# Output biases of two cross attentions: added to the residual rows by GpSimd in place of two TensorE products per batch

## What was changed

The columns of the two biases leave the split operands (`a_bo`, `w_bo`; the operand array is also no longer rounded up to 1024 columns), and the biases come in f32, the same in all 128 partitions, behind the small constants. The two bias matmuls go from both projections. GpSimd adds the bias to the `X` rows of a whole group, once the norm of that group has read them. VectorE waits for that at the first residual of a group, and steps the counter `passed` (`settle`).

```diff
-    ("a_q", D), ("a_k", D), ("a_v", D), ("a_o", D), ("a_bo", D),
+    ("a_q", D), ("a_k", D), ("a_v", D), ("a_o", D),
-NSPLIT = -(-_n // CH) * CH
-FIRST_COLS = [(OFF["a_q"], 5 * D), (0, CH)]
+NSPLIT = -(-_n // 16) * 16
+FIRST_COLS = [(OFF["a_q"], 4 * D), (0, CH)]
-NSMALL = len(SMALL) - 1 + E0 * FC
+NSMALL = len(SMALL) - 1 + E0 * FC + 2 * D
...
 # narrow attention, TensorE
-                if latent:
-                    mm = product(pe, pO[:, :D], (oh[:], ol[:]), W.of("m_o", 0, D))
-                else:
-                    product(pe, pO[:, :D], (oh[:], ol[:]), W.of("a_o", 0, D), last=False)
-                    bh, bl = W.of("a_bo", 0, D)
-                    pe.matmul(pO[:, :D], c["row0"][:], bh, start=False, stop=False)
-                    mm = pe.matmul(pO[:, :D], c["row0"][:], bl, start=False, stop=True)
-                mm.then_inc(wo_ready, 1)
+                product(pe, pO[:, :D], (oh[:], ol[:]), W.of(f"{tag}_o", 0, D)).then_inc(wo_ready, 1)
...
 # narrow attention, VectorE, residual(g, b)
                 dve.wait_ge(wo_ready, lin(g, GB, b + 1))
+                if not latent and b == 0:
+                    dve.wait_ge(biased, lin(g, 1, 1))
+                    settle(dve, c)
...
 # narrow attention, GpSimd
+                def add_bias(g):
+                    n = bass.ds(lin(g, GB), GB)
+                    pool.wait_ge(x_norm, lin(g, GB, GB))
+                    settle(pool, c)
+                    pool.tensor_tensor(X[:, n, :], X[:, n, :], c["bias"](0), ALU.add).then_inc(biased, 1)
+
                 rows((None, 0))
+                add_bias((None, 0))
                 rows((None, 1))
+                add_bias((None, 1))
                 def ahead(g, p, nxt, nxt2):
                     if nxt2:
                         rows(shift(g, 2))
+                        add_bias(shift(g, 2))
...
 # wide attention, TensorE
                 for k in range(HB):
-                    product(pe, pY[:, :D], (oh[:, b % 2, k, :], ol[:, b % 2, k, :]), W.of("w_o", k * D, D),
-                            first=k == 0, last=False)
-                bh, bl = W.of("w_bo", 0, D)
-                pe.matmul(pY[:, :D], c["row0"][:], bh, start=False, stop=False)
-                pe.matmul(pY[:, :D], c["row0"][:], bl, start=False, stop=True).then_inc(wo_ready, 1)
+                    mm = product(pe, pY[:, :D], (oh[:, b % 2, k, :], ol[:, b % 2, k, :]), W.of("w_o", k * D, D),
+                                 first=k == 0, last=k == HB - 1)
+                mm.then_inc(wo_ready, 1)
...
 # wide attention, VectorE, residual(g, b)
                 dve.wait_ge(wo_ready, lin(g, GB, b + 1))
+                if b == 0:
+                    dve.wait_ge(biased, lin(g, 1, 1))
+                    settle(dve, c)
...
 # wide attention, GpSimd, step(g, p, b, nxt, nxt2); add_bias as above, with c["bias"](1)
                 if b == 1 and nxt2:
                     rows(shift(g, 2))
+                if b == 3 and nxt2:
+                    add_bias(shift(g, 2))
                 if count:
                     route.send(pool, away, first, count)
...
 # wide attention, GpSimd, begin()
                 rows((None, 1))
+                add_bias((None, 0))
+                add_bias((None, 1))
...
+            "bias": lambda k: small[:, NSMALL - (2 - k) * D:][:, :D].rearrange("p (o d) -> p o d", o=1).to_broadcast([P, GB, D]),
```

More of the change, by code:

```diff
@@ L41 @@
     ("ctx", NB * KC),
-    ("a_q", D), ("a_k", D), ("a_v", D), ("a_o", D), ("a_bo", D),
+    ("a_q", D), ("a_k", D), ("a_v", D), ("a_o", D),
     ("m_q", D), ("m_qs", D), ("m_kv", LAT), ("m_k", D), ("m_ks", D), ("m_v", D), ("m_o", D),
-    ("w_q", WHID), ("w_k", WHID), ("w_v", WHID), ("w_o", WHID), ("w_bo", D),
+    ("w_q", WHID), ("w_k", WHID), ("w_v", WHID), ("w_o", WHID),
     ("gate", E0), ("gate_b", E0), ("router", E1), ("b2", E0 * D),
@@ L266, in narrow_attention @@
         oh_done, ol_done, wo_ready, res_done = sem("oh_done"), sem("ol_done"), sem("wo_ready"), sem("res_done")
-        own = sem("own")
+        own, biased = sem("own"), sem("biased")
         block = ctx.enter_context(nc.Block())
@@ L1403, in wide_attention @@
         s_ready, neg, exp_done = sem("s_ready"), sem("neg"), sem("exp_done")
+        biased = sem("biased")
         rec_done, shared, w_turned, w_kept = sem("rec_done"), sem("shared"), sem("w_turned"), sem("w_kept")
@@ L1823, in step, with add_bias @@
                     rows(shift(g, 2))
+                if b == 3 and nxt2:
+                    add_bias(shift(g, 2))
                 if count:
                     route.send(pool, away, first, count)
+            def add_bias(g):
+                n = bass.ds(lin(g, GB), GB)
+                pool.wait_ge(x_norm, lin(g, GB, GB))
+                settle(pool, c)
+                pool.tensor_tensor(X[:, n, :], X[:, n, :], c["bias"](1), ALU.add).then_inc(biased, 1)
             def begin():
@@ L2893, in lay_out @@
         "a_q": a["L0_xattn_Wq"][:, perm_q], "a_k": a["L0_xattn_Wk"][:, perm_k], "a_v": a["L0_xattn_Wv"],
-        "a_o": a["L0_xattn_Wo"], "a_bo": row(a["L0_xattn_bo"]),
+        "a_o": a["L0_xattn_Wo"],
         "m_q": a["L0_ffn_Wq"].T[:, perm_q], "m_qs": a["L0_ffn_Wq"].T[:, swap_q], "m_kv": a["L0_ffn_Wdkv"].T,
@@ L2898, in lay_out @@
         "w_q": a["L1_xattn_Wq"], "w_k": a["L1_xattn_Wk"], "w_v": a["L1_xattn_Wv"],
-        "w_o": a["L1_xattn_Wo"].reshape(FC, P, D).transpose(1, 0, 2).reshape(P, -1), "w_bo": row(a["L1_xattn_bo"]),
+        "w_o": a["L1_xattn_Wo"].reshape(FC, P, D).transpose(1, 0, 2).reshape(P, -1),
         "gate": a["L0_ffn_gate_w"].T, "gate_b": row(a["L0_ffn_gate_b"]), "router": a["L1_ffn_router_w"].T,
@@ L2911, in lay_out @@
         small[:len(v), SM_OFF[name]] = v
-    small[:, SM_OFF["b1"]:] = a["L0_ffn_b1"].reshape(E0 * FC, P).T
+    small[:, NSMALL - 2 * D:] = np.concatenate([a["L0_xattn_bo"], a["L1_xattn_bo"]])[None]
+    small[:, SM_OFF["b1"]:NSMALL - 2 * D] = a["L0_ffn_b1"].reshape(E0 * FC, P).T
     return {"x": a["x"], "split": split, "late": np.ascontiguousarray(late), "small": small}
```

## The computation

```python
x = x + _L0_xattn_ref(_layernorm(x), ctx, ctx, ...)   # 16 heads of 8: concat @ Wo + bo
x = x + _L0_ffn_ref(_layernorm(x), ...)               # latent attention, then a mixture of 4 experts
x = x + _L1_xattn_ref(_layernorm(x), ctx, ...)        # 8 heads of 64: out @ Wo + bo
x = x + _L1_ffn_ref(_layernorm(x), ...)               # the best 2 of 8 experts
```

## The kernel as it stood

| what | value |
|---|---|
| time, median of 3 runs | 1807.85 us (1806.37 to 1810.48) |
| the profiled execution: own time / span | 1809.71 us / 1807.7 us |
| bias products of the narrow attention, first to last start | 50.9 to 374.7 us |
| bias products of the wide attention, first to last start | 1154.0 to 1500.7 us |
| GpSimd, `w_weights` scaling 128x616, 64 times | 78.0 us busy, 1219 ns each |

### Profiler output for the unedited kernel

One profiled execution on the slowest core, in us unless ns is written; L12 is line 12 of the kernel. 1 busy time (PEld: TensorE's weight loads), 2 busy tenths in 40 slices (PEclk: granted clock), 3 DMA queues, 4 the chain that ended last, 5 costly groups with the idle time before them and its releaser, 6 DMA issues. The chain is left out here.

```text
span 1807.7 us, 61900 instructions
## 1 busy us (share of the span) xinstructions
PE 1482.1 (82%) x22193; PEld 1098.8 (61%) x22194; DVE 1330.6 (74%) x3725; ACT 1185.1 (66%) x3016; POOL 735.3 (41%) x784
## 2 busy tenths in 40 slices
PE   3999999947999999997785995888888875799990
PEld 1666666625666666665443884566666654677880
DVE  4887788747999999975774664688888875566665
ACT  1776666723655555555774994798888873677770
POOL 1000000022333333321674554236766765766661
PEclk9999999957999999998998997799999987999995
DMA  3222122100100110010554222323333312232228
GB/s 93 64 60 63 57 64 64 32 10 28 38 32 26 37 37 29 29 37 18 214 211 151 78 75 82 102 82 100 105 107 100 93 49 63 80 108 86 75 69 279
DMA packets 127575, 141.29 MB, mean 78 GB/s; under 512 B 19251, under 2 KB 112182, under 8 KB 124880
## 3 DMA queue, kind: packets, MB, share of 16 engines
q1 hardware_dynamic: 105424, 108.12, 20.1%
q0 software_dynamic: 12928, 25.60, 4.1%
q10 hardware_dynamic: 8992, 4.47, 0.8%
HBM read 63.62 MB, written 53.14 MB: 65 GB/s over the span
## 5 line engine op out<-in xcount | busy, mean ns | idle before, releaser
L2681 POOL DMA_INDIRECT e_back<-e_out_rows,e_G x142 | 150.4, 1059 | 72.6 <-issue 49.8
L1587 ACT ACTIVATE w_weights<-w_pS,w_ng 128x77 f32<-128x77 f32 x512 | 158.6, 352 | 26.6 <-DVE w_ng L1699 25.6
L583 ACT ACTIVATE m_PT<-m_pS 128x1024 f32<-128x1024 f32 x128 | 130.5, 1020 | 59.8 <-PE m_pS L453 58.7
L583 ACT ACTIVATE a_PT<-a_pS 77x1024 f32<-77x1024 f32 x128 | 130.6, 1020 | 48.4 <-PE a_pS L453 47.6
L734 DVE TENSOR_REDUCE m_mx<-m_pM 128x8 f32<-128x1024 f32 x128 | 155.6, 1216 | 5.9 <-PE m_pM L424 4.7
L1218 POOL DMA_INDIRECT e_rows<-re_R,re_index x128 | 132.3, 1034 | 66.5 <-issue 44.8
L2702 DVE TENSOR_TENSOR e_gl<-e_g,e_gh 128x512 f16<-128x512 f32 x142 | 98.2, 692 | 58.8 <-ACT e_g L2657 55.4
L856 POOL TENSOR_SCALAR a_var<-a_aggr 128x4 f32<-128x4 f32 x16 | 3.1, 193 | 290.7 <-DVE a_aggr L658 290.7
L1810 POOL TENSOR_TENSOR w_weights<-w_weights,w_rec 128x616 f32<-128x616 f32 x64 | 78.0, 1219 | 102.7 <-DVE w_rec L1704 102.0
L1587 ACT ACTIVATION_READ_ACCUMULATOR w_weights<-w_pS,w_ng 128x1 f32 x512 | 119.5, 233 | 0.0
L2654 ACT ACTIVATE e_gh<-e_pU 128x512 f16<-128x512 f32 x142 | 84.9, 598 | 46.5 <-PE e_pU L138 46.5
(11 more groups left out here) (397 smaller groups left out, 5534.3 us busy)
## 6 DMA issues: line engine op xcount, KB each, us to landing
e_G<-e_rows SPq DMA_DIRECT2D x106, 132.0 KB, 2.3
w_keys<-e_key_stage SPq DMA_DIRECT2D x16, 616.0 KB, 3.3
w_K<-w_keys SPq DMA_DIRECT2D x16, 616.0 KB, 5.1
e_B<-e_back SPq DMA_DIRECT2D x16, 512.0 KB, 6.9
w_values<-e_G SPq DMA_DIRECT2D x8, 616.0 KB
w_values<-e_out_rows SPq DMA_DIRECT2D x8, 616.0 KB
SH<-w_values SPq DMA_DIRECT2D x8, 616.0 KB
SL<-w_values SPq DMA_DIRECT2D x8, 616.0 KB
```

What stands on the lines that cost most here:

```text
L583: act.activation(PT[:NK, b % 2, 8 * half:8 * half + 8, :], pS[:NK, :, :], ACT.Exp, scale=float(1.0 / np.sqrt(HD))).then_inc(exp_done, 1)
L1587: ac = act.activation(weights[:, b % 2, n, :], pS[:, n // HB, n % HB, :KC], ACT.Exp, bias=ng[:, b % 2, n:n + 1], scale=-1.0, accum_out=sum ...
L2681: pool.indirect_dma_start(out=back, out_offset=bass.IndirectOffsetOnAxis(ap=G[:, r, s, D:D + 1].bitcast(I32), axis=0), in_=out_rows[:, r, ...
```

## Timing with the edit

The edit cost 1.1% of the run time.

| kernel | time (median) | ratio to before, 95% interval |
|---|---|---|
| before | 1807.85 us | |
| with the change | 1828.28 us (1826.39 to 1831.63) | 1.0112 [1.0097, 1.0127] |

The change makes the kernel 20.4 us slower. The profiled execution took 1831.63 us, its span is 1829.5 us.

What follows compares the result with a forecast made beforehand. VectorE's residual add waiting for the projection bounds much of the narrow attention, ScalarE's exponentials mostly the wide one. Terms -3.2 - 0.5 + 3.5 - 1, about -1 us, gave 1806.5 us, range 1800 to 1814 us.

Steps and rivals of the forecast that it cites:

- GpSimd is nearly idle there: First (narrow) attention: GpSimd has almost no other work, so no loss was counted for its bias add there.
- The narrow attention ends 3.7 us earlier by the shorter projection: First attention: 38 waits of VectorE's residual add shorten by 0.11 us, 4.2 us; about 1 us off, 0.5 us from narrower pieces.
- The wide add takes 1.0 us: GpSimd's 128x512 bias add in the wide attention, timed by its columns from a 128x616 product of 1.22 us.
- The wide attention loses 3.5 us by late scalings: Wide attention: the add delays GpSimd's weight scaling; about seven groups without slack lose 0.5 us net each, 3.5 us.
- The named wait: Wide attention: TensorE waits for weights GpSimd scales before transposing them, 14 times, 10.5 us before the change.
- The strongest way to a slower end: Wide attention: all 14 waits for GpSimd grow by the full 1.0 us and nothing is saved there, giving 1818 us.

## Looking back

### Why the prediction was wrong

The main cause is the length of GpSimd's two adds. With adds of one column and all else as changed the kernel takes 1805.28 us, 1.2 us less than before; the full adds, 1.27 us for a group of four batches, bring it to 20.4 us over before. They cost in two ways. VectorE's instructions with two operands in SBUF, and its `tensor_scalar` within SBUF, stand still while an add runs: letting the narrow add start only behind the negation that it held up took 5.4 us away. And the wide add makes GpSimd's next scaling of weights late, so that TensorE idles for it and then, in most of these places, runs at its lower clock: a memset in front of the short wide adds, which holds the queue about as long and no VectorE instruction, cost 7.0 us at the median and 15 to 20 us in four executions of ten.

- **"GpSimd is nearly idle there", so the narrow add costs nothing: this step failed first.** It looked at GpSimd's own time alone. In 14 of the 16 groups the add held up the product that makes `ng` (the negation), for which TensorE waits, by 0.45 us, 6.3 us in all; the narrow attention ended 3.9 us later, where 3.7 us earlier (4.2 saved, 0.5 by narrower staged pieces, 1 lost to an extra wait) were forecast.
- **The narrow attention ends 3.7 us earlier by the shorter projection: somewhat too much.** With the adds of one column it ended 2.3 us earlier than before (372.8 against 375.1 us), in another trace of the same narrow code 3.4 us. VectorE's wait for the projection, of which 4.2 us were to go, fell from 23.1 to 21.6 us in the changed kernel.
- **The wide add takes 1.0 us: 1.26 us measured.** The forecast took the time by the columns from GpSimd's scaling of 616 columns (1.22 us). The add costs GpSimd 1.9 times what VectorE needs for a like add of 128x512 within SBUF (0.68 us, the fetched rows added to `X`). The Trainium skill, page "GPSIMD Engine Reference", section "Engine selection", puts such elementwise work with two inputs at about twice VectorE's time; the trace agrees.
- **The wide attention loses 3.5 us by late scalings: 16.8 us measured. This term missed by most.** The named wait was real, but longer: the forecast had 0.5 us net in each of about seven groups, and in five odd groups (every second group of four batches) TensorE waited 2.2 to 2.4 us at the first step in place of 1.0. And it had a second price that stood in no step: in four of the five TensorE then ran its transposes at the lower clock (1.99 us for eight in place of 1.10). The first two steps of these four groups grew by 2.6 us each, those of the fifth, where the clock stayed at full speed, by 0.35 us; 10.7 us in all.
- **VectorE held up in the wide attention: in no step.** The fourth steps of the groups, where products of two SBUF operands run into the add, grew by 5.9 us; some 2 us of these lie beside the scaling of weights, which now comes later and holds one product up for 1.86 us in place of 1.45. The strongest way to a slower end that the prediction named (all 14 waits for GpSimd longer by a whole add) had neither the clock nor these hold-ups, and stopped at 1818 us.

How much of the 16.8 us each of the two takes is known only roughly. By place it is 10.7 us behind late scalings and 5.9 us where VectorE is held up. With the adds moved to another place of GpSimd's queue, where the scaling is not late and the clock is as before, the wide attention still lost 5.5 us to hold-ups. With the memset, which holds no VectorE instruction up, the kernel lost about 6 us in six executions of ten and 15 to 20 us in four. Cutting the wide add into four pieces took 13.2 us away, but changed both: the granted clock from 1240 to 1480 us went from 0.90 back to the 0.96 of the kernel before, and VectorE's hold-ups beside adds and scaling became shorter. Why the clock falls after some of these waits and not after others is open.

The trace of the kernel before showed how VectorE is held up. Two products of the same form (VectorE, groups by form, whole span: busy us, mean ns, idle before):

```profile
L1110 DVE SCALAR_TENSOR_TENSOR re_R<-X,re_aggr,re_rstd 128x128 f32<-128x128 f32 x64 | 26.1, 467 | 1.8 <-POOL re_rstd L1197 1.8
...
L1684 DVE SCALAR_TENSOR_TENSOR w_xn<-X,w_aggr,w_rstd 128x128 f32<-128x128 f32 x64 | 19.2, 344 | 1.4 <-POOL w_rstd L1806 1.3
```

and the timeline at one of them, four such products in 2.23 us beside GpSimd's scaling of weights:

```profile
1350.94 2.23 DVE L1110 SCALAR_TENSOR_TENSOR re_R<-X,re_aggr,re_rstd 128x128 f32<-128x128 f32 x4
1351.00 1.22 POOL L1810 TENSOR_TENSOR w_weights<-w_weights,w_rec 128x616 f32<-128x616 f32 x1
```

A mean of 467 ns beside 344 ns for the same work means that some were held up: nine here, by 0.2 to 1.5 us, each beside GpSimd's scaling of weights, which reads SBUF. The Trainium skill, page "SBUF — State Buffer", section "Who interferes with whom", states it: "A DVE instruction with two SBUF inputs contends with a GpSimd instruction that reads SBUF", and not with one that only writes it. The runs agree: `re_marked` with two SBUF inputs took 1.22 us beside the add and 0.22 us beside the memset, and the residual add with one input in PSUM never more than 0.29 us. `ng` and `re_v`, made by `tensor_scalar` from one SBUF input, took up to 0.74 and 1.14 us beside an add, 0.17 and 0.16 us elsewhere. The same section of the Trainium skill says that `tensor_scalar` can contend too, in a mode that uses two ports; which mode these ran in no run here shows.

### What to carry to other kernels

Work given to GpSimd isn't free because GpSimd is idle: look which VectorE instructions with two operands in SBUF, or `tensor_scalar` within SBUF, run in that time, and whether another engine waits for them. A group whose mean lies well over that of a like group is the trace's sign of it. Look also what stands behind the new work in GpSimd's queue, and whether TensorE, waiting for that, falls to its lower clock: the granted clock of the stretch shows it. If the add must stay there, let it start behind the instruction that matters (5.4 us here) or cut it into short ones (13.2 us).

### What the runs showed of the hardware

A longer idle of TensorE could be paid twice, but its length alone did not decide. After waits of 2.2 to 2.4 us in the changed kernel the eight transposes that followed took 1.99 us at the lower granted clock in four groups, and 1.10 us in a fifth; after waits of 2.7 to 3.0 us, with the wide add in pieces, 1.10 us in four groups of five; with the adds at another place, 1.99 us twice after waits of 0.6 to 0.7 us.

A GpSimd memset of 1.00 us left VectorE's products of two SBUF operands alone (0.22 us), where an add of 1.26 us held the same instruction for its whole length (1.22 us). Beside the same adds VectorE's norm statistics, which read `X` alone, took their usual 0.28 us.
